# Graph network on one core: three gated steps over 32 groups, with the groups taken four at a time

## The diff under test

The slots are ordered in rounds of 12: groups 0 to 3 take step 0, 1 and 2 in turn, then groups 4 to 7, and so on, with no empty slot, 96 in all. The first layers of groups 0 to 3 run in a prologue on all engines, each in another PSUM pair, and the gate weights have a semaphore each and are summed and split one by one between them. For the first four slots the graph product takes the normalized rows of h0 as the stationary operand, as float32 and unsplit, so that the result comes with features on the partitions and needs no transpose and no scratch; h0 is kept in plain batch order there and copied into the other order later (`first_rows`). The first layers of the other groups stay one part in three slots. The final state of a group is transposed and moved at `output_slot`, which is up to 6 slots later than that of its step (not for the last four groups), and two such moves can fall in one slot. Rings grow to 4 (`x_in`) and 8 (`h_t`, `h0_nat`), while `a_blocks` and `a_landed` go from two buffers to one. The order of the operations inside a later slot is as before, but that the state blocks of an output stand behind those of the last update.

```diff
+    X_RING = 4
+    H_RING = 8
...
+    ROUND = FOUR * STEPS
+    SLOTS = GROUPS * STEPS
+    def at(s):
+        return FOUR * (s // ROUND) + s % FOUR, s % ROUND // FOUR
     def slot_of(g, t):
...
-    def at(s):
-        t = s % 3
-        g = s // 3 - t
-        return (g, t) if 0 <= g < GROUPS else None
+        return ROUND * (g // FOUR) + FOUR * t + g % FOUR
+    def output_slot(g):
+        return slot_of(g, STEPS - 1) + 1 + (0 if g >= GROUPS - FOUR else 2 * (g % FOUR))
     def group_at(s, offset):
-        g, rest = divmod(s - offset, 3)
-        return g if rest == 0 and 0 <= g < GROUPS else None
-    BEGIN = -6
-    END = slot_of(GROUPS - 1, STEPS - 1)
-    SLOTS = [s for s in range(BEGIN, END + 1) if at(s) is not None]
-    nth = {s: n for n, s in enumerate(SLOTS)}
-    GRAPH, WEIGHTS, NORM = -6, -4, -3
-    SUM_UP, RESULT = 2 + 8, 3 + 8
+        g, rest = divmod(s - offset, STEPS)
+        return g if rest == 0 and FOUR <= g < GROUPS else None
+    def output_at(s, offset):
+        return [g for g in range(GROUPS) if output_slot(g) + offset == s]
+    GRAPH, WEIGHTS, NORM = -12, -10, -9
+    SUM_UP, RESULT, STORE = 1, 2, 3
+    END = output_slot(GROUPS - 1) + STORE
+    MOVES = []
+    for s in range(END + 1):
+        if 1 <= s <= SLOTS and at(s - 1)[1] < STEPS - 1:
+            MOVES.append(at(s - 1))
+        MOVES += [(g, STEPS - 1) for g in output_at(s, 0)]
+    nth_move = {step: m for m, step in enumerate(MOVES)}
     x_groups = x.rearrange("(n b) m d -> n m b d", b=G)
     out_groups = out.rearrange("(n b) m d -> n m b d", b=G)
...
@@ -123,6 +138,17 @@
         def by_node(ps):
             return ps[:, :, :].rearrange("p c (b d) -> p (c b) d", d=D)
+        def in_batches(h0):
+            return h0[:, :, :, :].rearrange("p i c x -> p (i c x)").rearrange("p (b d) -> p b d", d=D)
+        def first_banks(g):
+            return (ps_a, ps_l, ps_h, ps_l)[g] if g < FOUR else ps_l
+        def first_parts(g):
+            return (nat_hi, nat_lo) if g in (1, 3) else (ax_hi, ax_lo)
...
+            def graph_by_features(g):
+                pe.wait_ge(h0_ready, g + 1)
+                if g == 0:
+                    pe.wait_ge(y_added, 1)
+                else:
+                    pe.wait_ge(a_lo_ready, g)
+                rows = in_batches(h0_nat[FOUR + g])
+                for c in range(C):
+                    for b in range(G):
+                        mm = pe.matmul(ps_a[:, c, :].rearrange("p (j b e) -> p j b e", b=G, e=Q)[:, :, b, :],
+                                       rows[:, b, c * P:(c + 1) * P], adjt[:, :].rearrange("p (j e) -> p j e", e=Q),
+                                       start=True, stop=True)
+                mm.then_inc(a_done, 1)
             def graph(s):
-                n = nth[s]
+                n = s - FOUR
+                if n < 0:
+                    graph_by_features(s)
+                    return
                 pe.wait_ge(nat_hi_ready, n + 1)
                 if n >= 1:
                     pe.wait_ge(a_blocks_ready, n)
+                else:
+                    pe.wait_ge(a_lo_ready, FOUR)
                 for c in range(C):
                     for k, (w, v) in enumerate(((adj_hi, nat_hi), (adj_lo, nat_hi), (adj_hi, nat_lo))):
                         if c == 0 and k == 2:
...
-                    pe.wait_ge(hv_ready, 2 * n)
+                    pe.wait_ge(y_added, 3)
                 else:
-                    pe.wait_ge(gates_ready, 3)
+                    split_product(ps_r, "w4", a_hi[half], a_lo[half], False, True, r_done, a_parts)
+                    pe.wait_ge(hv_ready, 2 * s)
                 split_product(ps_h, "w5", a_hi[half], a_lo[half], True, False)
-                if n == 0:
+            def gates(s):
...
+            def first_layer(s):
                 if (g := group_at(s, GRAPH)) is not None:
                     first_graph(g)
                 if (g := group_at(s, WEIGHTS)) is not None:
-                    if g == 0:
-                        pe.wait_ge(w0_ready, 1)
                     first_weights(g)
-                if s in nth:
-                    gates(s)
+            pe.wait_ge(adj_in, 16)
+            first_graph(0)
+            first_graph(1)
+            pe.wait_ge(w0_ready, 1)
+            first_weights(0)
+            first_graph(2)
+            first_weights(1)
+            first_weights(2)
+            first_graph(3)
+            graph(0)
+            first_weights(3)
+            a_products(0)
+            graph(1)
+            pe.wait_ge(gates_ready, 3)
+            state_product(0)
+            first_layer(0)
+            gates(0)
+            for s in range(1, SLOTS):
+                if s + 1 < SLOTS:
+                    if s + 1 == FOUR:
+                        pe.wait_ge(adj_ready, 1)
+                    graph(s + 1)
+                state_product(s)
+                first_layer(s)
+                a_products(s)
+                gates(s)
...
             def first_norm(g):
                 act.wait_ge(h0_shift, g + 1)
+                if FOUR <= g < 2 * FOUR:
+                    act.wait_ge(a_done, g - FOUR + 1)
+                    act.wait_ge(h0_blocks_ready, g - FOUR + 1)
                 _, _, _, rstd, _, shift = h0_norm
                 for b in range(G):
-                    nm = act.activation(rows_of(h0_nat[g % NAT_RING], b),
-                                        x_in[g % 2][:, b, :].rearrange("p (c i f) -> p c i f", c=C, f=Q),
-                                        ACT.Identity, bias=shift[:, b:b + 1], scale=rstd[:, b:b + 1])
+                    if g < FOUR:
+                        nm = act.activation(in_batches(h0_nat[FOUR + g])[:, b, :], x_in[g % X_RING][:, b, :],
+                                            ACT.Identity, bias=shift[:, b:b + 1], scale=rstd[:, b:b + 1])
+                    else:
+                        nm = act.activation(rows_of(h0_nat[g % NAT_RING], b),
+                                            x_in[g % X_RING][:, b, :].rearrange("p (c i f) -> p c i f", c=C, f=Q),
+                                            ACT.Identity, bias=shift[:, b:b + 1], scale=rstd[:, b:b + 1])
                 nm.then_inc(h0_ready, 1)
+            def first_rows(g):
+                act.wait_ge(h0_ready, g + 1)
+                for b in range(G):
+                    cp = copy(rows_of(h0_nat[g], b), in_batches(h0_nat[FOUR + g])[:, b, :].rearrange(
+                        "p (c i f) -> p c i f", c=C, f=Q))
+                cp.then_inc(rows_ready, 1)
...
             act.wait_ge(w0_in, 16)
             copy(w0_hi[:, :, :], w0_raw[:, :, :]).then_inc(w0_hi_ready, 1)
+            first_graph_high(0)
+            act.wait_ge(adj_in, 16)
             copy(adj_hi[:, :], adjt[:, :]).then_inc(adj_hi_ready, 1)
-            for s in range(BEGIN, END + 5):
-                if s - 1 in nth:
+            first_graph_high(1)
+            first_graph_high(2)
+            act.wait_ge(gate_sum, 1)
+            gate_high("w4")
+            first_norm(0)
+            first_graph_high(3)
+            graph_high(0)
+            act.wait_ge(gate_sum, 2)
+            gate_high("w5")
+            first_norm(1)
+            act.wait_ge(gate_in["u3"], 16)
+            gate_high("u3")
+            state_high(0)
+            graph_high(1)
+            act.wait_ge(gate_sum, 4)
+            gate_high("w3")
+            act.wait_ge(gate_in["u5"], 16)
+            gate_high("u5")
+            act.wait_ge(biases_ready, 1)
+            for s in range(END + 1):
+                if 1 <= s <= SLOTS:
                     candidate(s - 1, 1)
-                if s + 2 in nth:
+                if FOUR <= s + 2 < SLOTS:
                     node_high(s + 2)
-                if s + 1 in nth:
+                if 2 <= s + 1 < SLOTS:
                     state_high(s + 1)
                 if (g := group_at(s, GRAPH)) is not None:
                     first_graph_high(g)
-                if s == BEGIN + 1:
-                    act.wait_ge(gate_sum, 4)
-                    for name in NAMES:
-                        copy(gate_hi[name][:, :, :], gate_raw[name]).then_inc(gates_hi_ready, 1)
-                if s in nth:
-                    if nth[s] == 0:
-                        act.wait_ge(biases_ready, 1)
+                if s < SLOTS:
                     reset_gate(s)
                     reset_high(s)
-                if s + 1 in nth:
+                if s == 0:
+                    state_high(1)
+                    first_norm(2)
+                if 2 <= s + 1 < SLOTS:
                     graph_high(s + 1)
+                if s == 1:
+                    first_norm(3)
+                if s < FOUR:
+                    first_rows(s)
                 if (g := group_at(s, NORM)) is not None:
                     first_norm(g)
-                if (g := group_at(s, RESULT)) is not None:
+                for g in output_at(s, RESULT):
                     result_norm(g)
-                if s in nth:
+                if s < SLOTS:
```

(209 more changed lines are left out.)

190 lines of the change are left out of this document (84 added, 106 removed).

## What the kernel has to compute

```python
y = einsum('nm,bmd->bnd', adj, x)
x = layernorm(x + einsum('bnd,do->bno', y, weight) + bias)
h = x
for _ in range(3):
    a = einsum('nm,bmd->bnd', adj, h)
    av = concatenate([a, a], axis=-1)
    z = sigmoid(lin(av, w3_w, w3_b) + lin(h, u3_w, u3_b))
    r = sigmoid(lin(av, w4_w, w4_b) + lin(h, u3_w, u3_b))
    hv = tanh(lin(av, w5_w, w5_b) + lin(r * h, u5_w, u5_b))
    h = (1.0 - z) * h + z * hv
return layernorm(x + h)
```

## Where the time went without the edit

| | |
|---|---|
| Time, median of 3 runs | 1696.18 us (1695.82 to 1697.6) |
| Profiled execution | 1698.56 us, span 1696.7 us |
| PE busy | 1614.2 us (95%), 7616 matmuls |
| DVE busy | 1450.4 us (85%) |
| ACT busy | 946.3 us (56%) |
| POOL busy | 246.0 us (15%) |
| DMA | mean 161 GB/s |
| Granted clock of PE, mean of the span | 0.974 |

### One profiled run, no edit

How to read it: one execution, slowest core, us unless ns; L and a number is a source line. 1 busy time by engine, 2 the same in 40 slices (tenths; PEclk the granted TensorE clock), 3 DMA queues, 4 the chain that set the end, 5 groups by cost and what they waited for, 6 DMA issues and landing times.

```text
span 1696.7 us, 21577 instructions
## 1 busy us (share of the span) xinstructions
PE 1614.2 (95%) x7616; PEld 1355.4 (80%) x7616; DVE 1450.4 (85%) x1902; ACT 946.3 (56%) x1353; POOL 246.0 (15%) x295
## 2 busy tenths in 40 slices
PE   5689999999999999999999999999999999999883
PEld 4578888888888888888888888888888888888662
DVE  4577899988999998899989899998989999898763
ACT  2345566656566655655665565566556566656432
POOL 1001111111111111111111111111111111110001
PEclk7799999999999999999999999999999999999987
DMA  4244454555555455555545555554555555445331
GB/s 147 87 137 155 143 186 159 159 164 178 182 178 172 156 170 163 173 186 169 175 156 171 159 177 186 165 166 166 167 162 180 186 162 173 159 158 180 126 121 63
DMA packets 198012, 272.45 MB, mean 161 GB/s; under 512 B 19216, under 2 KB 169232, under 8 KB 197904
## 3 DMA queue, kind: packets, MB, share of 16 engines
q1 hardware_dynamic: 197904, 271.07, 50.2%
HBM read 136.78 MB, written 134.22 MB: 160 GB/s over the span
## 4 chain that ended last, share of the span: by engine, by line
PE 92%; DVE 3%; DMA 2%; SPq 1%; ACT 1%; issue 1%; POOL 0%; ACTq 0%; POOLq 0%; DVEq 0%
PE ps_r L274 46%; PE ps_h L274 30%; PE ps_a L310 8%; PE ps_l L296 5%; PE ps_l L286 3%; DMA a_scratch_b<-a_blocks_b 0%; DMA a_scratch_a<-a_blocks_a 0%; DMA bias_in<-biases 0%; DVE hv L587 0%; DMA a_landed_a<-a_scratch_a 0%; DMA a_landed_b<-a_scratch_b 0%; DVE hv L584 0%; SPq L193 0%; DVE nat_lo L501 0%; DVE a_blocks_b L549 0%
## 5 line engine op out<-in xcount | busy, mean ns | idle before, releaser
L446 ACT ACTIVATE rh<-ps_r,bias_r 128x512 f32<-128x512 f32 x192 | 132.4, 690 | 153.4 <-PE ps_r L274 153.4
L384 ACT ACTIVATE rh_hi<-rh 128x512 fp32r<-128x512 f32 x192 | 119.2, 632 | 104.9 <-DVE rh L574 104.4
L464 ACT ACTIVATE hv<-ps_h,bias_h 128x512 f32<-128x512 f32 x192 | 130.9, 687 | 69.4 <-PE ps_h L274 69.0
L501 DVE TENSOR_TENSOR rh_lo<-rh,rh_hi 128x512 fp32r<-128x512 f32 x192 | 126.5, 690 | 9.2
L668 POOL TENSOR_TENSOR out_var_eps_sb<-out_meanvar,eps 128x4 f32<-128x4 f32 x32 | 7.6, 238 | 849.0 <-DVE out_meanvar L512 849.0
L587 DVE TENSOR_TENSOR hv<-hv,z_sb 128x1024 f32<-128x1024 f32 x96 | 117.7, 1226 | 10.0
L274 PE MATMUL ps_r<-a_hi_b,w_hi 128*128 128x512 f32 x384 | 120.5, 395 | 4.2 <-ACT a_hi_b L384 4.2
L460 ACT ACTIVATE z_sb<-ps_r,bias_z 128x512 f32<-128x512 f32 x192 | 120.4, 673 | 4.7 <-PE ps_r L274 4.5
L274 PE MATMUL ps_r<-h_hi,u_hi 128*128 128x512 f32 x384 | 121.1, 397 | 1.3 <-ACT z_sb L460 1.3
L274 PE MATMUL ps_r<-h_lo,u_hi 128*128 128x512 f32 x384 | 120.3, 395 | 0.8 <-DVE h_lo L501 0.8
L274 PE MATMUL ps_r<-h_hi,u_lo 128*128 128x512 f32 x384 | 120.7, 396 | 0.0
(11 more groups left out here) (177 smaller groups left out, 4056.3 us busy)
## 6 DMA issues: line engine op xcount, KB each, us to landing
a_scratch_a<-a_blocks_a SPq DMA_DIRECT2D x48, 512.0 KB, 2.6
a_landed_a<-a_scratch_a SPq DMA_DIRECT2D x192, 128.0 KB, 3.0
h_scratch_a<-h_blocks_a SPq DMA_DIRECT2D x48, 512.0 KB, 4.3
h_landed_a<-h_scratch_a SPq DMA_DIRECT2D x192, 128.0 KB, 2.9
a_scratch_b<-a_blocks_b SPq DMA_DIRECT2D x48, 512.0 KB, 2.6
a_landed_b<-a_scratch_b SPq DMA_DIRECT2D x192, 128.0 KB, 2.9
h_scratch_b<-h_blocks_b SPq DMA_DIRECT2D x48, 512.0 KB, 4.2
h_landed_b<-h_scratch_b SPq DMA_DIRECT2D x192, 128.0 KB, 2.8
```

Of the source, the lines that this page charges most:

```text
L384: return act.activation(dst, src, ACT.Copy)
L446: act.activation(rh[:, c, :], ps_r[:, c, :], ACT.Sigmoid, bias=bias_r[:, c:c + 1]).then_inc(r_ready, 1)
L464: act.activation(hv[:, c, :], ps_h[:, c, :], ACT.Tanh, bias=bias_h[:, c:c + 1]).then_inc(hv_ready, 1)
L501: return dve.tensor_tensor(dst, full, hi.bitcast(F32), ALU.subtract)
```

## Expected

PE was taken as the limit in the middle, waiting at both ends. Slot 0 to 60 us, 1421 for steps, 132 for first layers and 23 of tail give 1636; two allowances of 4 make 1644 us, range 1631 to 1662.

## On the chip

New time over old: 0.969, so faster.

The changed kernel takes 1643.5 us (median of 4 runs, 1639.28 to 1650.06), and the kernel before, run beside it, 1696.72 us. The ratio is 0.969 with an interval of 0.9656 to 0.9723: 53 us faster. The profiled execution is the fastest of the four, 1639.28 us with a span of 1637.5 us.

What follows compares the result with a forecast made beforehand.

Steps and rivals of the forecast that it cites:

- The main cause: Both ends of the program: PE waits 20 of the first 42 us and 10 of 40 from 1620; dense order removes this.
- The front: Start to end of slot 0: 60 us, as before, but with four first layers done and no trip of the aggregate.
- The dense slots: Behind slot 0: 95 steps at 14.96 us (1421 us) and 28 first layers at 4.7 us (132 us).
- waits in the first dense slots and a clock that rises late: First dense slots: an allowance of 4 us for waits and a late clock.
- stalls in the rounds: Slots with two state moves: 4 us, as DVE has 1.25 us more of transpose, twice a round, against 1.5 us slack.
- The tail: Behind the last matmul: unchanged, 23 us.
- The step that failed: Rounds: a 1.25 us extra DVE transpose where two state moves share a slot was to cause 4 us of stalls.
- The other side: Every slot: trips or DVE late, 0.6 us of PE wait in each of 95, about 1701 us; slower given 0.03.

## Looking back

### Why the prediction was right in its sum and wrong on the waits of the middle

**The main cause.** The gain of 53 us comes from the two ends of the program. There the kernel before had slots without a step and steps that waited for their own transposes and scratch trips; the dense order of four groups and the prologue take this out. With half of the groups left out of both kernels the difference was 57.9 us (902.7 against 844.9), no less than with all of them (1696.7 against 1643.5). By the traces the front lost 59.6 us to waits and low clock before and loses 20.8 now, the end lost 27.2 and loses nothing, the middle lost nothing and loses 5.1, and the graph products by features cost 1.7 us of matmul time: 38.8 + 27.2 - 5.1 - 1.7 = 59.2 us, the difference of the two spans (the gain of 53 us is that of the medians). That the gain lies at the ends is shown by the runs; how it is shared between front and end is read from the traces alone.

**The front.** The forecast put the end of slot 0, with four first layers done, at 60 us (62.5 before); it was at 58.6 in one trace and 60.0 in another. The product straight into feature layout is a part of this: with the first four slots through transpose and DRAM scratch the kernel took 1654.2 us, so this part is worth 11 to 12 us and the order with the prologue about 43. What still costs there is the load of the first x (a wait of 5.4 us) and one of 5.7 us for the first reset gate, which the chain follows back to the first layer of the fourth group (`x_in_d`) and to the preparation of the gate weights, not to a scratch trip of the aggregate:

```profile
42.04 1.23 DVE x_in_d L655
...
46.19 0.70 DVE result_a L775
...
50.29 0.70 ACT rh L557
```

**The dense slots.** The forecast took 1553 us for 95 steps and 28 first layers, from 14.96 us a step and 4.7 a first layer, and 8 us of waits on top. In the profiled run, from the end of slot 0 to the last matmul, it was 1555.6 us, so the matmul work was sized well and the waits too high for that run. Of the 8 us, 4 were for waits in the first dense slots and a clock that rises late: nothing of the kind came, as PE was busy without a gap from 62.5 to 142 us at a granted clock of 1.00. The other 4, for stalls in the rounds, stand against 5.1 us, of which 3.1 are traced waits. The median run is 4 us longer than the profiled one, for no reason that a trace shows, so that the sum of 1644 us met the median of 1643.5 is in part luck.

**The tail.** It was taken as unchanged, 23 us, and measured 23.3.

**The step that failed.** The forecast blamed the waits in the rounds on one more transpose of DVE in the slots with two state moves (and took a slot as 16.7 us, where a third of its 49.6 us for a group is 16.5). In the trace of the changed kernel this transpose is not on the chain in front of the longest of these waits. The last 25 us of that chain go through SyncE's queue: writes to scratch of 4.2, 5.0 and 3.4 us one behind the other, each waited for before its read is issued, and the read of the aggregate (4.6 us) last. The Trainium skill, page "DMA: Bandwidth & Descriptors", section "Anatomy of one DMA — SWDGE (gpsimd) path", says that a semaphore wait happens on the issuing sequencer and not in the DMA engines; this trace agrees, as the h0 trip and the aggregate's read stood behind waits for other writes, on another path than the gpsimd one of that section. The 26 us before them go through DVE, which had got an earlier aggregate late, had the sums of an output to do and did not catch up. So the size was near, but by this chain the cause was two resources with little slack, one behind the other, and not the transpose. With the output's move put behind the next slot's trips, the waits of PE for ACT's reset gate grew by 7.5 us and the kernel took 1653.7 us, 11 us more: the delay had moved to the next state, and about 5 us of the loss are not in the waits. That kernel was expected at 1637 us, so the simple remedy was wrong, though its chain runs through the same queue. With every output moved at once, so that no slot has two moves, the sums and statistics of four outputs stood in four slots in a row, the chain ran through DVE for two slots, PE waited 14.3 us for the update gate in place of 3, and the kernel took 1662.8 us. The spreading of the outputs, two slots apart, is thus worth about 20 us, for 3 us of waits of PE.

**The other side.** The forecast's worst case, 0.6 us of wait in each of 95 slots, did not come: PE waited for the update gate in 4 slots, 3.1 us in all. No wait of PE in the traces is put down to the one aggregate buffer; the kernel was not tried with two.

**What stays open.** The changed kernel's runs spread over 8 to 11 us (1639 to 1650, and 1639 to 1647 on another chip), those of before over 2. Two traces, 3.1 us apart, show 1.4 us at the front and 1.8 us in the dense slots; a run of the long kind was not traced. No run has the queue relieved without a load on DVE or the other way round, so the shares of the two in the waits of the middle stay open.

### What to carry to other kernels

When the limiting engine has no idle time in the middle, price a new order of the stages by the ends alone: count the work that is left when the dense part stops, and compare it with the time that it takes. Half of the groups in both kernels shows at once whether a gain belongs to the ends or to the middle. When deferred work is spread over slots, look at every serial resource that it meets, the queue that issues the transfers as well as the engine that computes: here both ways of moving it in time made the kernel slower, by 11 us where the pair of transfers stayed together and by 20 us where they were parted and the computing engine was crowded.

### What the runs showed of the hardware

The write of 512 KB to DRAM scratch took a median of 3.4 to 4.4 us for the state in the changed kernel, but 5.0 us for the second of two moves in front of the longest wait, and 5.9 and 6.0 us on the chain of the kernel with the output's move put back. Each read back in quadrants holds SyncE for 4 issues, three of them of about 0.43 us and the first of 0.31, 1.7 us in all.

The granted clock of TensorE (a mean of its two levels, 1.2 and 2.4 GHz) in the first 20 us was 1.00 in one run of the same program and 0.91 in another, and 0.81 in both from 42 to 60 us, where PE was busy for 11.4 of 18 us. The Trainium skill, page "TensorE: Matmul & The Clock Gate", section "Part 1: The HAM clock gate (the "warmup" mystery)", says that the throttled clock is the default state and activity releases it; the 0.81 beside the idle time agrees. Of the 1.4 us by which slot 0 ended later, the difference in the first 20 us is worth at most 0.6; the rest came behind PE's wait of 5.7 us, where the first 12 gate matmuls took 5.46 us in that run and 4.71 in the other, against 2.72 at the full clock.
